# Two sequences through eleven stages: a turn loop in lockstep, and the same work unrolled and merged by virtual time

## The chip, the core and the metric

The kernel runs on one core of a Trainium2 chip. The metric is device time in microseconds (us) of one execution; the kernel before takes 2258.46 us (median of 3 runs, 2257.38 to 2260.18). Engines in the rows below: PE is TensorE's matmul, PEld its weight load, DVE is VectorE, ACT is ScalarE, POOL is GpSimdE, SP is the sync engine, which here issues all transfers.

## What is computed

The input is 8 sequences of 256 tokens with 128 features, in float32. Eight layers follow each other, each as x = layernorm(x + layer(x)); no sequence needs another one.

```python
x = L0_attn_x                                    # (8, 256, 128)
x = _layernorm(x + _L0_attn_ref(x, ...))         # linear attention, elu + 1
x = _layernorm(x + _L0_ffn_ref(x, ...))          # 8 experts, 128 -> 512 -> 128, the best one counts
x = _layernorm(x + _L1_attn_ref(x, ...))         # 16 heads of 8, rotary, softmax
x = _layernorm(x + _L1_ffn_ref(x, ...))          # 2 inner layers: local attention (8 heads of 64) + gated FFN
x = _layernorm(x + _L2_attn_ref(x, ...))         # 8 heads of 16, second-order Taylor attention
x = _layernorm(x + _L2_ffn_ref(x, ...))          # ternary weights, 512 hidden, silu gate, two gelus
x = _layernorm(x + _L3_attn_ref(x, ...))         # 16 heads of 64, tanh / cos / sin, causal
x = _layernorm(x + _L3_ffn_ref(x, ...))          # shared expert + 8 routed ones, top 2
```

## The kernel before

The program names the stages l0 to l7 after these layers; l3 (the two inner layers) is run twice, each time as an attention and a feed-forward part. All engines run the same outer loop: `with pe.Fori(0, TURNS) as c`, and likewise for the other engines, TURNS = 4. A turn takes two sequences (STREAMS = 2), numbered s = 0 and 1, through all stages. Each sequence has its own buffers: activations x, res, xT, scratch scr and opr in SBUF, and four banks P[s][0..3] of PSUM. Weights that don't fit at once are shared by both sequences: region_a holds l1's weights and then l5's, region_b l3's and then l7's. The sync engine (line 460 on) reloads a region when both sequences have passed the stage that used it, stores x at the turn's end and then loads the next x.

Inside a turn the order is written by hand for each engine. Most stages run in lockstep: each step is done for s = 0 and then for s = 1 (`for s in S2: ...`), so while the other engines work for one sequence PE works for the other. l1 and l7, the two layers with experts, run whole for s = 0 and then whole for s = 1. In l1 and l7 PE alternates up-projections (`up`) and down-projections (`down`); an up-projection's result is read by ScalarE and VectorE, a down-projection's by VectorE.

The steps that the prediction speaks of: l2's rows, where for each of 4 groups of heads i and 4 quarters j PE makes scores into bank 0 (`l2_scores`), VectorE takes their maxima (`l2_maxes`, line 1594), and the next scores wait for that; after four, PE transposes the maxima (`l2_max`) and VectorE copies them (`l2_max_rows`, lines 1603 and 1604); beside them run `l2_shifted` (PE), `l2_exps` (ScalarE) and `l2_values` (PE). l3's heads: `l3_scores` (PE), `l3_mask` (VectorE, line 1676), `l3_exp` (ScalarE, line 1220), `l3_turn` (PE), `l3_keep_pT` (VectorE), `l3_values` (PE), with an opening before them in which queries and keys are normed and rotated on ScalarE, VectorE and GpSimdE; PE waits for the end of that at line 712. `normed` (line 1463) ends each layernorm. All matmuls go through one helper, so most of them have line 500.

A wait counts events of a semaphore over the turns. `Signal.at(turn, k)` gives the count, here with the loop's register as turn:

```python
def at(self, turn, k=0):
    return turn * self.track.total + (self.track.before + self.offset + k + 1)
```

Each engine executes its instructions strictly in the program's order; a step that waits holds those behind it.

Of the kernel before, what the change touches and what calls it, by code (L numbers as in the profile page):

```python
# [222 lines left out]


def build(nc, x_in, small_in, l1_in, l3_in, l5_in, l7_in, const_in, constr_in, out, links):
    with ExitStack() as ctx:
# [201 lines left out]
        class Links:  # L428


            def __init__(self, name, eng, turn):
                self.name, self.eng, self.turn, self.n = name, eng, turn, 0

            def __call__(self, ins):
                ins.then_inc(chain[self.name], 1)
                self.n += 1
                self.eng.wait_ge(chain[self.name], self.turn * links[self.name] + self.n)

            def close(self):
                if links[self.name] != max(self.n, 1):  # L440
                    raise ValueError(f"LINK {self.name} {max(self.n, 1)}")
# [5 lines left out]
        def _(sp):  # L447
# [13 lines left out]
            with sp.Fori(0, TURNS) as c:  # L461

# [9 lines left out]
                for s in S2:  # L472
                    sp.wait_ge(x_ready[s], x_ready.at(c, X_OF[6]))
                sp.dma_start(region_a[:, 0:N_L1W], l1_in).then_inc(s_wa, 16)
                for s in S2:
                    sp.wait_ge(x_ready[s], x_ready.at(c, n_x - 1))
                    sp.dma_start(out[2 * c + s, :, :].rearrange("(t p) d -> p t d", p=128), x[s][:, :, :]
                                 ).then_inc(out_done[s], 16)

                    sp.wait_ge(out_done[s], out_done.at(c, 15))  # L480
                    load_x(c + 1, s)
            for s in S2:
                sp.wait_ge(x_in_done[s], x_in_done.per_turn * (TURNS + 1))
            sp.wait_ge(s_wa, 32 * TURNS + 16)
# [7 lines left out]
        def _(pe):  # L492
# [4 lines left out]
            with pe.Fori(0, TURNS) as c:  # L497

                def mm(out_, lhsT, rhs, start=True, stop=True):
                    return pe.matmul(out_, lhsT, rhs, start=start, stop=stop)  # L500

                def transpose_x(s, k, src=x, ready=None):

                    if ready is not None:
                        pe.wait_ge(ready[s], ready.at(c))
                    if k == 0:
                        pe.wait_ge(x_in_done[s], x_in_done.at(c, 15))
                        pe.wait_ge(x_ready[s], x_ready.at(c, -1))
                    else:
                        pe.wait_ge(x_ready[s], x_ready.at(c, k - 1))  # L510
                    for t in range(2):
                        ins = pe.transpose(P[s][0][:, 128 * t:128 * t + 128], src[s][:, t, :], ident)  # L512
                    ins.then_inc(xTp[s], 1)

                def transposed(s, k):
                    pe.wait_ge(xT_ready[s], xT_ready.at(c, k))

                def l0_project(s):
                    ins = mm(P[s][1][:, 0:256], W("l0_w", 0, 128), xT[s][:, :])
                    for t in range(2):  # L520
                        ins = mm(P[s][2][:, 256 * t:256 * t + 256], xT[s][:, 128 * t:128 * t + 128], W("l0_w", 128, 384))
                    ins.then_inc(l0_qkv[s], 1)

                def l0_state(s):
                    pe.wait_ge(l0_qk[s], l0_qk.at(c))
                    pe.wait_ge(l0_v_in[s], l0_v_in.at(c))
                    pe.wait_ge(l0_ones[s], l0_ones.at(c))
                    for t in range(2):
                        ins = mm(P[s][3][:, 0:129], l0_r[s][:, 1, 128 * t:128 * t + 128], l0_v[s][:, t, 0:129], t == 0, t == 1)
                    ins.then_inc(l0_kv[s], 1)  # L530

                def l0_read(s):
                    pe.wait_ge(l0_kvs_in[s], l0_kvs_in.at(c))
                    for t in range(2):
                        ins = mm(P[s][1][:, 129 * t:129 * t + 129], l0_r[s][:, 0, 128 * t:128 * t + 128], l0_kvs[s][:, 0:129])
                    ins.then_inc(l0_out[s], 1)

                def l1_logits(s):
                    for t in range(2):
                        ins = mm(P[s][3][:, 8 * t:8 * t + 8], xT[s][:, 128 * t:128 * t + 128], W("l1_gate"))  # L540
                    ins.then_inc(l1_lg[s], 1)

                def l1(s):
                    w1 = region_a[:, 0:E0 * F0].rearrange("p (e f) -> p e f", e=E0)
                    w2 = region_a[:, E0 * F0:N_L1W].rearrange("p (e f d) -> p e f d", e=E0, f=4)
                    pe.wait_ge(s_wa, n_wa * c + 16)

                    def up(n):
                        e, p = divmod(n, 2)
                        if n >= 3:  # L550
                            m = n - 3
                            reader = l1_hd if m % 2 else l1_ha
                            pe.wait_ge(reader[s], reader.at(c, m // 2))
                        for f in range(2):
                            ins = mm(P[s][n % 3][:, 256 * f:256 * f + 256],
                                     w1[:, e, 128 * (2 * p + f):128 * (2 * p + f) + 128], xT[s][:, :])
                        ins.then_inc(l1_z[s], 1)

                    def down(e):
                        pe.wait_ge(l1_ha[s], l1_ha.at(c, e))  # L560
                        pe.wait_ge(l1_hd[s], l1_hd.at(c, e))
                        if e == 0:
                            pe.wait_ge(l1_mask[s], l1_mask.at(c))
                        else:
                            pe.wait_ge(l1_acc[s], l1_acc.at(c, e - 1))
                        for t in range(2):
                            for f in range(4):
                                ins = mm(P[s][3][:, 128 * t:128 * t + 128],
                                         ex_h[s][:, e % 2, f, 128 * t:128 * t + 128], w2[:, e, f, :], f == 0, f == 3)
                        ins.then_inc(l1_y[s], 1)  # L570

                    up(0)
                    up(1)
                    for e in range(E0):
                        if e + 1 < E0:
                            up(2 * e + 2)
                            up(2 * e + 3)
                        else:
                            pe.wait_ge(l1_mask[s], l1_mask.at(c))
                            pe.wait_ge(l1_hd[s], l1_hd.at(c, e - 1))  # L580
                            for t in range(2):
                                ins = pe.transpose(P[s][1][0:8, 128 * t:128 * t + 128], ex_mk[s][:, t, :], ident)
                            ins.then_inc(l1_mTp[s], 1)
                        down(e)
                    pe.wait_ge(l1_mT[s], l1_mT.at(c))
                    pe.wait_ge(l1_acc[s], l1_acc.at(c, E0 - 1))
                    for t in range(2):
                        ins = mm(P[s][3][:, 128 * t:128 * t + 128], ex_mT[s][0:8, 128 * t:128 * t + 128], W("l1_b2", rows=8))
                    ins.then_inc(l1_y[s], 1)

                def l2_down(s):
                    mm(P[s][1][:, 0:256], W("l2_down"), xT[s][:, :]).then_inc(l2_ct[s], 1)
                    mm(P[s][2][:, 0:256], W("l2_kr"), xT[s][:, :])
                    mm(P[s][2][:, 256:512], W("l2_krs"), xT[s][:, :]).then_inc(l2_kp[s], 1)

                def l2_up(s):
                    pe.wait_ge(l2_cts[s], l2_cts.at(c))
                    mm(P[s][3][:, 0:256], W("l2_qr"), at_ct[s])
                    mm(P[s][3][:, 256:512], W("l2_qrs"), at_ct[s])
                    mm(P[s][0][:, 0:256], W("l2_qc"), at_ct[s])  # L600
                    mm(P[s][0][:, 256:512], W("l2_kc"), at_ct[s]).then_inc(l2_qp[s], 1)
                    for t in range(2):
                        ins = mm(P[s][1][:, 128 * t:128 * t + 128], at_ct[s][:, 128 * t:128 * t + 128], W("l2_v"))
                    ins.then_inc(l2_v[s], 1)

                def stack(s, full):
# [10 lines left out]
                def l2_scores(s, i, j):  # L617

                    if j == 0:
                        pe.wait_ge(l2_qm[s], l2_qm.at(c, i))  # L620
                        if i:
                            pe.wait_ge(l2_mu[s], l2_mu.at(c, i - 1))
# [328 lines left out]
                for s in S2:  # L951
                    transpose_x(s, 0)
# [1257 lines left out]
```

## Time and profile before

| | |
|---|---|
| median of 3 runs | 2258.46 us (2257.38 to 2260.18) |
| span of the profiled execution | 2253.1 us |
| PE busy | 1815.1 us, 81% |
| PE weight load busy | 1465.9 us, 65% |
| VectorE busy | 1127.6 us, 50% |
| ScalarE busy | 921.1 us, 41% |
| GpSimdE busy | 302.1 us, 13% |
| mean granted clock of TensorE | 0.890 |

The span is the time from the first to the last instruction of one profiled execution. Busy times of the engines overlap. The granted clock is 1 when TensorE has its full 2.4 GHz and 0.5 when it has 1.2 GHz; a mean lies between. A stretch of the span is named by its start and end in us from the span's start.

### The profile page before, as it was taken

The numbers are of one execution on the slowest core, as the hardware profiler recorded it, in microseconds if no ns is written. First come the engines' busy times: TensorE is split into PE (matmuls) and PEld (weight loads), VectorE is DVE, ScalarE is ACT, GpSimd is POOL, SyncE is SP. The second block draws the span as 40 slices with busy tenths as digits, with TensorE's granted clock in tenths as the row PEclk, the third lists the DMA queues.
The fourth block names the chain that finished last, engine by engine and source line by source line (L and its number), as shares of the span: only waits on it lengthen the run. The fifth ranks groups of instructions, "written<-read, shape, count | busy, mean of one in ns | idle before, by whom it ended". The sixth has DMA issues, their size and how long they took to land.

```text
span 2253.1 us, 33694 instructions
## 1 busy us (share of the span) xinstructions
PE 1815.1 (81%) x11536; PEld 1465.9 (65%) x11536; DVE 1127.6 (50%) x3260; ACT 921.1 (41%) x2584; POOL 302.1 (13%) x295
## 2 busy tenths in 40 slices
PE   6886877989788687798978967778887786787898
PEld 5774765758677466675867745657676774575667
DVE  4456563255445666325545566632454456653345
ACT  1154554243215555433312555543331246454333
POOL 0004131000000422000000043200000004310000
PEclk9987987999899898799989989879898998887999
DMA  5100001010110000110011000011001100001100
GB/s 240 52 1 1 1 1 64 28 48 6 63 52 1 1 1 1 64 57 19 6 63 52 1 1 1 1 64 75 1 7 62 52 1 1 1 1 64 75 1 10
DMA packets 8099, 69.90 MB, mean 31 GB/s; under 512 B 624, under 2 KB 5232, under 8 KB 5360
## 3 DMA queue, kind: packets, MB, share of 16 engines
q1 hardware_dynamic: 7920, 67.63, 7.6%
q8 instruction: 98, 1.61, 0.3%
q14 instruction: 81, 0.66, 0.1%
HBM read 66.58 MB, written 1.05 MB: 30 GB/s over the span
## 4 chain that ended last, share of the span: by engine, by line
PE 50%; issue 25%; DVE 12%; POOL 6%; ACT 6%; DMA 1%; DVEq 0%; POOLq 0%; SPq 0%; ACTq 0%
PE P L500 47%; POOL tiny L2025 2%; POOL rstd L2011 2%; ACT scr L1258 1%; DVE tiny L1594 1%; PE P L512 1%; POOL scr L2033 1%; PE P L730 1%; DVE scr L1666 1%; ACT opr L1157 1%; DVE x L1463 1%; POOL scr L425 1%; ACT opr L1249 1%; DVE scr L1809 1%; DVE stats L1451 1%
## 5 line engine op out<-in xcount | busy, mean ns | idle before, releaser
L500 PE MATMUL P<-scr 128*32 128x256 f32 (+4 forms) x2112 | 267.2, 349 | 17.2 <-ACT scr L1258 8.2
L2011 POOL TENSOR_TENSOR rstd<-ve,const 128x2 f32<-128x2 f32 x80 | 56.9, 711 | 1524.0 <-DVE ve L1457 1501.8
L500 PE MATMUL P<-opr 128*128 128x256 f32 (+1 forms) x896 | 211.0, 333 | 45.6 <-ACT opr L1164 33.9
L500 PEld LDWEIGHTS P<-scr 128*128 128x128 f32 (+2 forms) x2112 | 183.8, 153 | 71.8 <-issue 21.0
L500 PEld LDWEIGHTS P<-opr 128*128 128x128 f32 x896 | 159.7, 218 | 93.0 <-issue 46.1
L500 PE MATMUL P<-xT,region_a 128*128 128x256 f32 x640 | 164.2, 409 | 0.2 <-DVE scr L1785 0.2
L500 PEld LDWEIGHTS P<-region_a,scr 128*128 128x128 f32 x1152 | 138.7, 192 | 19.5 <-issue 7.8
L500 PE MATMUL P<-region_a,scr 128*128 128x128 f32 x1152 | 141.6, 276 | 11.6 <-DVE res L1537 4.6
L500 PE MATMUL P<-xT,region_b 128*128 128x256 f32 x576 | 144.6, 396 | 2.7 <-DVE scr L1856 2.7
L1676 DVE CUSTOM_DVE_ANT_0 scr<-P,const,tiny 128x128 f32<-128x128 f32 (+1 forms) x256 | 92.6, 414 | 100.9 <-PE P L500 100.9
L500 PEld LDWEIGHTS P<-xT,region_a 128*128 128x128 f32 x640 | 128.2, 208 | 18.3 <-DVE scr L1785 0.6
L1220 ACT ACTIVATE scr<-scr,tiny 128x128 f32<-128x128 f32 (+1 forms) x256 | 113.5, 445 | 60.2 <-DVE tiny L1676 59.9
L500 PE MATMUL P<-region_b,scr 128*128 128x128 f32 (+1 forms) x1024 | 129.8, 276 | 6.3 <-DVE res L1866 6.3
L500 PEld LDWEIGHTS P<-region_b,scr 128*128 128x128 f32 (+1 forms) x1024 | 126.3, 191 | 12.7 <-DVE res L1866 3.9
L500 PE MATMUL P<-region_b,shT 128*128 128x512 f32 x192 | 107.3, 710 | 31.0 <-DVE scr L1644 19.0
L500 PE MATMUL P<-scr,qTm 128*128 128x128 f32 (+1 forms) x512 | 110.7, 366 | 17.0 <-ACT scr L1212 16.7
L512 PE MATMUL P<-const,x 128*128 128x128 f32 x160 | 38.6, 330 | 103.9 <-DVE x L1463 63.3
L1131 ACT ACTIVATE scr<-P,small 128x256 f32<-128x256 f32 x128 | 53.6, 470 | 167.0 <-PE P L500 167.0
L500 PE MATMUL P<-opr,constr 128*128 128x256 f32 x512 | 107.6, 308 | 16.9 <-DVE scr L1585 16.0
L500 PEld LDWEIGHTS P<-xT,region_b 128*128 128x128 f32 x576 | 108.3, 199 | 19.5 <-DVE scr L1856 6.5
L2025 POOL TENSOR_TENSOR tiny<-tiny,const 128x8 f32<-128x8 f32 (+1 forms) x48 | 106.9, 2242 | 92.9 <-DVE tiny L1631 92.9
L500 PE MATMUL P<-scr,region_a 128*128 128x256 f32 x512 | 111.8, 379 | 0.0
(194 smaller groups left out, 3234.8 us busy)
## 6 DMA issues: line engine op xcount, KB each, us to landing
region_a<-in_l SPq DMA_DIRECT2D x5, 4096.0 KB, 12.5
region_b<-in_l SPq DMA_DIRECT2D x4, 3456.0 KB, 11.7
region_b<-in_l SPq DMA_DIRECT2D x4, 3114.0 KB, 10.2
region_a<-in_l SPq DMA_DIRECT2D x4, 2816.0 KB, 10.4
small<-in_small SPq DMA_DIRECT2D x1, 2588.0 KB, 23.6
const<-in_const SPq DMA_DIRECT2D x1, 1304.5 KB, 6.4
region_b<-in_constr SPq DMA_DIRECT2D x1, 1280.0 KB, 9.1
x<-in_x SPq DMA_DIRECT2D x10, 128.0 KB, 2.2
```

Source lines behind the costliest of these rows:

```text
L425: ins = engine.tensor_tensor(b[:, :, k, :], q[:, :, 1 - k, :], sin, ALU.mult)
L500: return pe.matmul(out_, lhsT, rhs, start=start, stop=stop)
L512: ins = pe.transpose(P[s][0][:, 128 * t:128 * t + 128], src[s][:, t, :], ident)
L730: ins = pe.transpose(P[s][h % 2][:, 128 * b:128 * b + 128], l3_sm[s][:, h % 2, 128 * b:128 * b + 128], ident)
L1131: ins = nc.scalar.activation(ex_h[s][:, e % 2, f, :], P[s][2 * e % 3][:, 256 * f:256 * f + 256], ACT.Relu, bias=W("l1_b1", 4 * e + f, 4 * ...
L1157: nc.scalar.mul(qmask[s][i], f32(qst[s]), C(name, i, i + 1)).then_inc(done[s], 1)
L1220: ins = nc.scalar.activation(b, b, ACT.Exp, scale=-1.0, bias=tiny[s][:, a + t:a + t + 1], accum_out=tiny[s][:, 128 + 8 * t + h:129 + 8 * t ...
L1249: nc.scalar.copy(dst[:, 2 * (n % 2):2 * (n % 2) + 2, :], P[s][n][:, :].rearrange("p (j n) -> p j n", j=2)).then_inc(l4_stin[s], 1)
L1258: nc.scalar.activation(at_p[s][:, j, :], P[s][n % 2][:, :], ACT.Square, scale=0.25 * 0.5 ** 0.5, bias=C("root_half")).then_inc(l4_sq[s], 1)
L1676: ins = v.tensor_tensor_reduce(l3_sm[s][:, h % 2, lo:hi], P[s][h % 2][:, lo:hi], C("band", lo, hi), inverses(s, t, 0)[:, h:h + 1], 3.0e38, ...
L2011: g.tensor_tensor(rstd[s][:, :], ve[s][:, :], C("mhalf", 0, 2), ALU.pow).then_inc(rstd_ready[s], 1)
L2025: g.tensor_tensor(tiny[s][:, 32 + a:32 + b], tiny[s][:, a:b], C("mhalf", 0, b - a), ALU.pow).then_inc(l3_rn[s], 1)
```

## The change

The loop over turns is unrolled on every engine; the turn is now a Python number for each sequence, `turn[s]`, so every wait has a constant. Each engine's work for one sequence is written as one generator per stage, which yields a virtual time (us within the stage) before each step. `weave` runs both sequences' generators through all four turns and always takes the step that is due first, so that the steps of the two are merged into one order per engine. PLAN gives the stages' virtual lengths, 370 in a turn, and the second sequence begins LAG = 60 later. The steps themselves, their waits, their buffers and their instructions stay. The sync engine keeps its order; its last turn no longer loads l1's weights and x for a turn that doesn't come. The count of chained instructions per turn (LINKS) isn't needed any more.

The core of the diff, cut:

```diff
+L1_END, L2_HEADS, L2_END, L3_HEADS, L6_HEADS, L7_END = 31.5, 13, 38, 16, 11, 27
+PLAN = (("l0", 0, 12), ("l1", 1, 35), ("l2", 2, 50), ("l3a", 3, 50, 0), ("l3f", 4, 15, 0), ("l3a", 3, 50, 1), ("l3f", 4, 15, 1),
+        ("l4", 5, 34), ("l5", 6, 27), ("l6", 7, 52), ("l7", 8, 30))
+LAG = 60
+def weave(turn, stages):
+    def stream(s):
+        begin = LAG * s
+        for turn[s] in range(TURNS):
+            for _, which, length, *layer in PLAN:
+                for at in stages[which](s, *layer):
+                    yield begin + at
+                begin += length
+    going = [stream(s) for s in range(STREAMS)]
+    due = [next(g) for g in going]
+    while going:
+        n = due.index(min(due))
+        step = next(going[n], None)
+        if step is None:
+            del going[n], due[n]
+        else:
+            due[n] = step
...
-            with sp.Fori(0, TURNS) as c:
-
+            for c in range(TURNS):
...
-                for s in S2:
-                    sp.wait_ge(x_ready[s], x_ready.at(c, X_OF[6]))
-                sp.dma_start(region_a[:, 0:N_L1W], l1_in).then_inc(s_wa, 16)
+                if c + 1 < TURNS:
+                    for s in S2:
+                        sp.wait_ge(x_ready[s], x_ready.at(c, X_OF[6]))
+                    sp.dma_start(region_a[:, 0:N_L1W], l1_in).then_inc(s_wa, 16)
...
-
-                    sp.wait_ge(out_done[s], out_done.at(c, 15))
-                    load_x(c + 1, s)
+                    if c + 1 < TURNS:
+                        sp.wait_ge(out_done[s], out_done.at(c, 15))
+                        load_x(c + 1, s)
...
-            with pe.Fori(0, TURNS) as c:
...
+            turn = [0] * STREAMS
...
+                up(0)
+                up(1)
+                for e in range(E0):
+                    yield 2 + 3.5 * e
+                    if e + 1 < E0:
+                        up(2 * e + 2)
+                        yield 2 + 3.5 * e + 1.75
+                        up(2 * e + 3)
...
+                    down(e)
...
+                for i in range(4):
+                    for j in range(4):
+                        yield L2_HEADS + 4.5 + 5 * i + j
+                        l2_shifted(s, i, j)
+                        if i < 3:
+                            l2_scores(s, i + 1, j)
+                    yield L2_HEADS + 4.5 + 5 * i + 4
+                    if i < 3:
+                        l2_max(s, i + 1)
+                    l2_values(s, i)
...
+            def pe_l3a(s, L):
...
+                for h in range(LH + 2):
+                    yield L3_HEADS + 3 * h
+                    if h < LH:
+                        l3_scores(s, L, h)
+                    if 0 < h <= LH:
+                        l3_turn(s, L, h - 1)
+                    if h > 1:
+                        l3_values(s, L, h - 2)
...
+            weave(turn, (pe_l0, pe_l1, pe_l2, pe_l3a, pe_l3f, pe_l4, pe_l5, pe_l6, pe_l7))
```

ScalarE, VectorE and GpSimdE are written in the same way, each with its own nine generators and the same `weave` at its end.

## Rows read from the trace of the kernel before

**Rows 1.** The page: the span, and the engines' busy time and instructions.

```profile
span 2253.1 us, 33694 instructions
...
PE 1815.1 (81%) x11536; PEld 1465.9 (65%) x11536; DVE 1127.6 (50%) x3260; ACT 921.1 (41%) x2584; POOL 302.1 (13%) x295
```

**Rows 2.** Stretches of turn 2: l0, l1, l2, l3a, l3f, l3a, l3f, l4 to l7 (start:end, length, busy, clock).

```profile
574.90:588.00 13.10, 6.95 (x31) 5.16 (x29) 7.86 (x30) 2.22 (x7) 1.47 (x2) 0.89 0.50 214
588.00:660.00 72.00, 64.01 (x409) 57.93 (x408) 31.66 (x110) 15.25 (x37) 2.55 (x4) 0.95 0.00 1
660.00:740.00 80.00, 67.91 (x600) 55.96 (x600) 44.79 (x100) 34.25 (x60) 3.74 (x7) 0.87 0.10 37
740.00:812.00 72.00, 54.69 (x316) 42.03 (x316) 46.77 (x133) 40.05 (x173) 25.75 (x17) 0.86 0.00 1
812.00:827.00 15.00, 11.44 (x60) 9.22 (x60) 7.16 (x23) 6.46 (x13) 2.11 (x3) 0.89 0.00 0
827.00:897.00 70.00, 52.98 (x317) 41.43 (x316) 46.26 (x131) 41.28 (x173) 26.26 (x18) 0.88 0.00 1
897.00:912.00 15.00, 10.71 (x41) 7.72 (x40) 6.33 (x20) 6.59 (x13) 3.02 (x5) 0.77 0.00 1
912.00:961.00 49.00, 35.08 (x332) 27.26 (x331) 16.61 (x67) 20.76 (x36) 5.44 (x10) 0.78 0.19 73
961.00:1004.00 43.00, 41.61 (x202) 36.27 (x203) 7.98 (x24) 14.15 (x29) 0.77 (x2) 0.97 0.00 1
1004.00:1071.00 67.00, 55.61 (x284) 37.27 (x282) 32.61 (x69) 26.59 (x63) 2.07 (x3) 0.92 0.16 63
1071.00:1134.50 63.50, 52.93 (x303) 46.53 (x304) 32.25 (x114) 22.79 (x47) 1.54 (x4) 0.92 0.06 16
```

**Rows 3.** Waits: PE (line) for an engine (line): us in total, times, longest.

```profile
PE P L712 <- DVE scr L1666: 83.5, 8, 11.9
PE P L512 <- DVE x L1463: 63.3, 28, 4.3
...
PE P L512 <- DMA x<-in_x: 14.1, 3, 4.8
```

**Rows 4.** Timeline, l2's rows: start, us, engine, line, operation, count, idle before.

```profile
696.78 0.64 PE L500 MATMUL P<-opr 128*128 128x256 f32 x4
697.22 1.29 DVE L1594 TENSOR_REDUCE tiny<-P 128x2 f32<-128x512 f32 x2 [0.36 <-PE P L500]
...
698.43 0.40 DVE L1603 CAST opr<-P 4x256 fp32r<-4x256 f32 x1
...
707.93 0.40 DVE L1603 CAST opr<-P 4x256 fp32r<-4x256 f32 x1
```

**Rows 5.** Timeline, l1's experts on PE: one down-projection, one pair of up-projections.

```profile
632.61 1.95 PE L500 MATMUL P<-region_a,scr 128*128 128x128 f32 x16
...
634.40 1.89 PE L500 MATMUL P<-xT,region_a 128*128 128x256 f32 x8
...
636.13 1.95 PE L500 MATMUL P<-region_a,scr 128*128 128x128 f32 x16
```

**Rows 6.** Timeline of the sync queue: l3's weights, second and third load.

```profile
572.85 0.35 SPq L465 DMA_DIRECT2D region_b<-in_l  x1
...
1132.38 0.35 SPq L465 DMA_DIRECT2D region_b<-in_l  x1
```

**Rows 7.** Groups by line, ScalarE: first and last of eight groups of table loads.

```profile
L1314 ACT ACT_TABLE_LOAD x12 | 15.4, 1283 | 0.2
...
L1291 ACT ACT_TABLE_LOAD x4 | 5.1, 1283 | 0.1
```

**Rows 8.** The page: instruction queues (packets, MB, share); l1's weights (count, KB, us to land).

```profile
q8 instruction: 98, 1.61, 0.3%
q14 instruction: 81, 0.66, 0.1%
...
region_a<-in_l SPq DMA_DIRECT2D x5, 4096.0 KB, 12.5
```

More of the change, by code:

```diff
@@ L436, in __call__ @@
                 self.n += 1
[L437 to L441, printed above, removed]
+                self.eng.wait_ge(chain[self.name], self.n)
         block = ctx.enter_context(nc.Block())
@@ new lines, in mm, with transpose_x @@
+            def mm(out_, lhsT, rhs, start=True, stop=True):
+                return pe.matmul(out_, lhsT, rhs, start=start, stop=stop)
+            def transpose_x(s, k, src=x, ready=None):
+                if ready is not None:
+                    pe.wait_ge(ready[s], ready.at(turn[s]))
+                if k == 0:
+                    pe.wait_ge(x_in_done[s], x_in_done.at(turn[s], 15))
+                    pe.wait_ge(x_ready[s], x_ready.at(turn[s], -1))
+                else:
+                    pe.wait_ge(x_ready[s], x_ready.at(turn[s], k - 1))
+                for t in range(2):
+                    ins = pe.transpose(P[s][0][:, 128 * t:128 * t + 128], src[s][:, t, :], ident)
+                ins.then_inc(xTp[s], 1)
@@ L538, in l1_logits @@
[L538 to L553, printed above, removed]
-                        for f in range(2):
[L555 to L604, printed above, removed]
@@ new lines, in stack @@
+            def stack(s, full):
+                for w, (hi, lo, names) in enumerate(((0, 1, ("sel_kh", "sel_kl")), (2, 3, ("sel_qh", "sel_ql")))):
+                    for b in range(2):
+                        bank = P[s][2 * w + b]
+                        for j in (2 * b, 2 * b + 1):
+                            o = bank[:, 256 * (j % 2):256 * (j % 2) + 256]
+                            mm(o, CR(names[0], j), parts[s][:, hi, :], True, False)
+                            ins = mm(o, CR(names[1], j), parts[s][:, lo, :], False, True)
+                        ins.then_inc(full[s], 1)
@@ new lines, in l2_scores @@
+            def l2_scores(s, i, j):
+                if j == 0:
+                    pe.wait_ge(l2_qm[s], l2_qm.at(turn[s], i))
+                    if i:
+                        pe.wait_ge(l2_mu[s], l2_mu.at(turn[s], i - 1))
+                else:
+                    pe.wait_ge(l2_su[s], l2_su.at(turn[s], 4 * i + j - 1))
+                for t in range(2):
+                    ins = mm(P[s][0][:, 256 * t:256 * t + 256], qmask[s][i][:, j, 128 * t:128 * t + 128], kst[s][:, j, :])
+                ins.then_inc(l2_s[s], 1)
@@ L1387, in _ @@
[L1387 to L1401 removed]
+                        yield 13 + 5 * i + j
@@ L1424, in _, with act_l7 @@
+                    l6_keep_o(s, p)
+            def act_l7(s):
+                yield 0
+                keep_xT(s, 10)
+                yield from l7_silu(s, range(4))
+                l7_sigmoid(s)
+                yield from l7_silu(s, range(4, 2 * E3))
+            weave(turn, (act_l0, act_l1, act_l2, act_l3a, act_l3f, act_l4, act_l5, act_l6, act_l7))
         @block.vector
@@ new lines, in _, with spreads @@
+            turn = [0] * STREAMS
+            link = Links("dve", dve)
+            def spreads(s):
+                for t in range(2):
+                    ins = v.bn_stats(stats[s][:, t, :], res[s][:, t, :])
+                link(ins)
+                settle(dve)
+                for t in range(2):
+                    ins = v.bn_aggr(mv[s][:, t, :], stats[s][:, t, :])
+                link(ins)
+                v.tensor_scalar(ve[s][:, :], mv[s][:, :, 1], LN_EPS, None, ALU.add).then_inc(var_ready[s], 1)
@@ new lines, in normed, with norm @@
+            def normed(s, n):
+                dve.wait_ge(rstd_ready[s], rstd_ready.at(turn[s], n))
+                for t in range(2):
+                    ins = v.tensor_scalar(x[s][:, t, :], res[s][:, t, :], mv[s][:, t, 0:1], rstd[s][:, t:t + 1],
+                                          ALU.subtract, ALU.mult)
+                ins.then_inc(x_ready[s], 1)
+            def norm(n, total=None):
+                for s in S2:
+                    if total:
+                        total(s)
+                    spreads(s)
+                for s in S2:
+                    normed(s, n)
@@ new lines, in l1_relu @@
+            def l1_relu(s, e):
+                dve.wait_ge(l1_z[s], l1_z.at(turn[s], 2 * e + 1))
+                if e >= 2:
+                    dve.wait_ge(l1_y[s], l1_y.at(turn[s], e - 2))
+                for f in range(2):
+                    ins = v.tensor_scalar(ex_h[s][:, e % 2, 2 + f, :], P[s][(2 * e + 1) % 3][:, 256 * f:256 * f + 256],
+                                          W("l1_b1", 4 * e + 2 + f, 4 * e + 3 + f), 0.0, ALU.add, ALU.max)
+                ins.then_inc(l1_hd[s], 1)
@@ new lines, in l1_add @@
+            def l1_add(s, e):
+                dve.wait_ge(l1_y[s], l1_y.at(turn[s], e))
+                if e:
+                    dve.wait_ge(l1_acc[s], l1_acc.at(turn[s], e - 1))
+                for t in range(2):
+                    y = P[s][3][:, 128 * t:128 * t + 128]
+                    if e < E0:
+                        ins = v.scalar_tensor_tensor(out=res[s][:, t, :], in0=y, scalar=ex_mk[s][:, t, e:e + 1],
+                                                     in1=(res if e else x)[s][:, t, :], op0=ALU.mult, op1=ALU.add)
+                    else:
+                        ins = v.tensor_tensor(res[s][:, t, :], y, res[s][:, t, :], ALU.add)
+                ins.then_inc(l1_acc[s], 1)
@@ new lines, in l2_vals @@
+            def l2_vals(s):
+                dve.wait_ge(l2_v[s], l2_v.at(turn[s]))
+                dve.wait_ge(l2_xb[s], l2_xb.at(turn[s]))
+                for t in range(2):
+                    ins = v.tensor_tensor(at_v[s][:, t, :, 0:DH1],
+                                          P[s][1][:, 128 * t:128 * t + 128].rearrange("p (h d) -> p h d", h=H1),
+                                          W("l2_vb").rearrange("p (h d) -> p h d", h=H1), ALU.add)
+                ins.then_inc(l2_vs[s], 1)
@@ L1996, in _, with dve_l7 @@
+            def dve_l7(s):
+                yield from l7(s)
+                yield L7_END
+                spreads(s)
+                yield L7_END + 2
+                normed(s, 9)
+            weave(turn, (dve_l0, dve_l1, dve_l2, dve_l3a, dve_l3f, dve_l4, dve_l5, dve_l6, dve_l7))
         @block.gpsimd
```

2587 lines of the change are left out of this document (1295 added, 1292 removed).

## The prediction

> **What bounds the kernel now.** I read the page's busy shares first [rows 1]: TensorE (PE) is busy in 81% of the span, no other engine in more than half of it. That is a mean over unlike stages, so I cut one turn into its stages with the view of stretches [rows 2]. A turn takes 559.5 us, the distance between two loads of the layer-3 weights [rows 6]; four turns and 13.3 us of start make 2251 of the span of 2253.1. The median of the runs shown, 2258.46, is 5.4 us above the span; I make the sum against the span and add 5.4.
>
> In each row of [rows 2] look at PE busy and at the granted clock. Busy time at half clock counts double, so I take busy x clock as the work at full clock, for both sequences: l0 6.2, l1 60.8, l2 59.1, l3 attention 47.0 and 46.6, l3 feed-forward 10.2 and 8.2, l4 27.4, l5 40.4, l6 51.2, l7 48.7: 405.8 us a turn. Of the 559.5 us PE is idle 105.7 and loses 48.1 to the half clock. This 153.7 is all that a better order can win on PE. Where it lies: l1, l5 and l7 are nearly solid (64.0 of 72, 41.6 of 43, 52.9 of 63.5), l0, l3, l4 and the opening of l2 and l6 are not. The list of waits agrees: PE's longest are for l3's rotated queries and keys, 83.5 us in 8 waits, and for a normed x, 63.3 in 28 [rows 3].
>
> **Removed: the loop.** The loop's branch and register-valued counts go. I cost this at nothing: PE's only wait at a turn's end that the trace names is for x, 4.8 us at the longest [rows 3]. Unrolled code is not fetched more often either: the two instruction queues moved 1.61 and 0.66 MB [rows 8], 67 bytes for each of the 33694 executed instructions of [rows 1], so the loop body was already fetched anew each turn. The Trainium skill (Runtime: NRT & Kernel Launch, section Instruction fetch mechanics) says that a taken branch whose target is outside the fetched pages stalls the engine until it is fetched; by that the unrolling would win something at three turn ends, but no row here shows such a stall. The last turn also loses its reload of l1 weights and the two reloads of x: 2 us at the end.
>
> **Moved: everything else.** Before, both sequences stand in the same stage, and l1 and l7 run one sequence after the other. After, the order on each engine is by the planner's virtual time: a turn is 370 virtual us (12, 35, 50, 50, 15, 50, 15, 34, 27, 52, 30), and the second sequence is 60 behind. The engines still work strictly in the order written, so a step of one sequence that waits holds the other's next step too. Virtual time is no time: PE alone needs 405.8 for 370. I therefore go through the cycle in seven windows of the first sequence's virtual time, and give each three numbers: PE's work of both (stage work of one sequence, half of the above, spread evenly over its virtual length); what the same work takes before (half of each stage's length in [rows 2], in the same shares); and what I take.
>
> - 0 to 60 (l0, l1, opening of l2, beside l6 and l7): PE 80, before 104, taken 92.
> - 60 to 107 (rest of l2, opening of l3, beside l0 and l1): PE 60, before 79, taken 74.
> - 107 to 157 (l3 attention beside l2): PE 52, before 74, taken 73.
> - 157 to 222 (l3 beside l3): PE 56, before 86, taken 83.
> - 222 to 287 (l4, l5 beside l3): PE 62, before 90, taken 83.
> - 287 to 321 (l6 beside l4): PE 31, before 47, taken 42.
> - 321 to 370 (l6, l7 beside l5, l6): PE 65, before 80, taken 68.
>
> PE's sum is 406, before 560, taken 515. How I chose: in the first and the last window a sequence that keeps PE solid (an expert is 1.95 down and 1.89 up, 3.5 us a round [rows 5]) stands beside one full of waits, so I go about half way to PE's bound or further. In the middle, heads stand beside heads. There a sequence alone is slow: a row of l2 is four times scores, then a maximum, then the next scores into the same bank, 0.44 from the scores to the reduction and 0.65 for it [rows 4], about 1.15 with the hand-over, and 1.4 for turning the maxima: 6.0 us or more, where the planner gives it 5. Before, the two sequences' rows together take 9.5 us (698.43 to 707.93 [rows 4]): they already hide in each other. Apart, each sequence's row costs at least 6.0, so the overlap won elsewhere is mostly given back, and I stay near the old time. The bound on the other side: the windows cannot beat their own longest chain. By half to three quarters of the pair's length in [rows 2], a sequence needs alone some 13, 36, 58, 53, 15, 53, 15, 35, 27, 43, 29 for its stages; the windows then cannot go under 80, 60, 60, 68, 68, 35, 65, or 436 a turn.
>
> **Smaller terms, inside these bounds.** ScalarE's tables: before, 48 loads in eight groups, 1283 ns each [rows 7], 12 a turn. In the merged order l6's and l7's functions fall between l5's, l0's and l3's of the other sequence; going through the planner's times I count 19 to 21. 7 to 9 more are 9 to 12 us a turn on an engine that is busy 41% of the time: nothing if they fall into its idle time, all of it if each stands before a waited-for exponential; I take a quarter, 3 us, contained in the 515. This speaks against the change, and so does the Trainium skill (ScalarE: Activation LUTs, sections What ACT_TABLE_LOAD costs and Table sets: the hidden batching unit), which says to batch by table set and puts a switch at about 2.7 us with its drain; by that, an estimate, the extra loads would be 19 to 24 us a turn. The rows have 1283 ns, and the sum uses that. **Sync queue:** the shared weight regions are reloaded when both sequences have left a stage; the shortest slack in the plan is 22 virtual us (l1's weights, asked for at 348, used at 382), against 12.5 us to land [rows 8]: hidden, and if the second sequence slips by more than 10 us the excess stalls both. **x:** before, only one sequence's out and in is exposed, up to 4.8 us [rows 3]; after, both stand in the middle of the other's work, 0 to 10 us a turn; 5 is in the 515. VectorE and GpSimdE get the same instructions; VectorE's 282 us a turn leave room as a whole, though l2 beside l3 asks it for (44.8 + 46.8) / 2 = 46 us [rows 2] in a window of 73.
>
> **The sum.** 4 x 515 = 2060. Start 13. In the first turn the first sequence runs its first 60 virtual us alone: 66 in place of 92, so -26. At the end the second runs its last 60 alone, rest of l6 and l7: +55. Out +2. Span 2104, with 5.4 outside **2110**, 6.6% below the median. With the chain bound of 436, 1744 + 13 - 14 + 55 + 2 + 5 = 1805; with the old 560, 2240 + 13 - 38 + 55 + 2 + 5 = 2277.
>
> **Rivals.**
> 1. **The planner's lengths hold**, stretched only where PE is full: 430 to 475 a turn, 1780 to 1960. For it: PE is idle or at half clock for 153.7 us a turn. Against it: l2's row, 6.0 against a planned 5, and each engine's strict order.
> 2. **Slower: the two orders block each other.** Place: l2's rows and l3's heads. Each of the four steps of an l2 row may queue behind one block of l1 on PE (1.9 us [rows 5]), so a row of 6.0 becomes 13.6; the two sequences then take 27 for what takes 9.5 now. I have about 9 a row in my windows; 4.6 more x 4 rows x 2 sequences is 37 a turn. About 1 us more on each of l3's 32 heads makes 69: 584 a turn, 2370. It decides against the change once a row takes some 13 us or a turn 555.
> 3. **Nothing gained:** the old pairing hides as much as the new, 545 to 560 a turn: 2230 to 2280.
> That the change doesn't do what it says I exclude: the order is fixed in the program.
>
> **How the numbers follow.** Forecast (480 to 543 a turn, 1980 to 2230) 0.48; planner's lengths 0.22; blocking (2280 to 2450) 0.24; nothing gained 0.06. 0.2% (4.5 us) is about what a measurement of this kernel can tell from no change. Faster: 0.48 + 0.22 and a third of the last, 0.72; within 0.2%: 0.03; slower 0.25. The range reaches to the cases on both sides until some 0.2 is out: 1900 to 2330.
>
> **What would show it.** A turn (between loads of l3's weights) of 515, mean clock over 0.92, PE busy over 85%. If the planner holds: under 475 and l2's rows near 6 us. If blocking: rows over 12 us, VectorE and ScalarE idle behind waits of the other sequence, clock no better than 0.89. Table loads near 19 a turn check my reading of the order. I would be wrong most easily in windows three and four, for which the trace shows no pairing like theirs.

## The result and the profile after

The changed kernel takes **2346.3 us** (median; 2341.9 to 2347.4), the kernel before on the same chip 2257.9: ratio 1.0385, 95% interval 1.037 to 1.040. I forecast 2110, 6.6% faster, in a range up to 2330. It is 3.9% slower, on the other side and just outside the range.

The page of the changed kernel, span, busy line and the two instruction queues; it answers to [rows 1] and [rows 8]:

```profile
span 2344.7 us, 31161 instructions
...
PE 1844.0 (79%) x11536; PEld 1477.3 (63%) x11536; DVE 1096.5 (47%) x3260; ACT 951.4 (41%) x2602; POOL 291.1 (12%) x295
...
q8 instruction: 93, 1.52, 0.3%
q14 instruction: 58, 0.48, 0.1%
```

The same 11536 matmuls keep PE busy for 29 us more than in [rows 1]. Most of this is not the clock: laid over the trace's record of the granted clock, PE is busy at 1.2 GHz for 353 us before and for 367 after, and half of these 14 us, 7, is what the lower clock costs. Why the same matmuls take the other 22 us is not shown. The rest of the 92 us by which the span grew, 63 us, is idle time of PE.

The sync queue of the changed kernel, l3's weights; it answers to [rows 6]:

```profile
660.30 0.41 SPq L488 DMA_DIRECT2D region_b<-in_l  x1
1237.06 0.41 SPq L488 DMA_DIRECT2D region_b<-in_l  x1
1813.88 0.41 SPq L488 DMA_DIRECT2D region_b<-in_l  x1
```

A turn takes 576.8 us instead of 559.5. Four of them are 2307 of the span of 2344.7; start and end make 37.5 (I had taken 44).

The view of stretches of the changed kernel, turn 2, cut where my seven windows are cut: from the first sequence's start to the second's, to the second's l2, its l3, its second l3 layer, its l4, its l5, and to the first's next start. The columns are those of [rows 2]:

```profile
1141.10:1239.60 98.50, 86.96 (x511) 73.61 (x510) 47.35 (x158) 29.38 (x63) 4.67 (x8) 0.93 0.03 8
1239.60:1320.00 80.40, 67.52 (x496) 53.97 (x495) 43.59 (x117) 28.76 (x83) 9.41 (x10) 0.95 0.08 35
1320.00:1411.40 91.40, 69.92 (x474) 57.81 (x474) 42.20 (x113) 35.69 (x87) 8.07 (x8) 0.80 0.08 32
1411.40:1500.20 88.80, 65.73 (x376) 51.44 (x376) 52.29 (x154) 48.52 (x186) 27.61 (x21) 0.87 0.00 1
1500.20:1601.10 100.90, 73.04 (x452) 57.73 (x452) 38.85 (x136) 45.38 (x129) 19.30 (x21) 0.88 0.05 18
1601.10:1640.30 39.20, 28.84 (x223) 19.39 (x222) 15.79 (x40) 20.79 (x42) 0.70 (x1) 0.87 0.11 46
1640.30:1718.00 77.70, 66.89 (x356) 53.81 (x356) 32.23 (x98) 29.86 (x65) 2.19 (x4) 0.96 0.15 58
sum 576.90, PE 458.90 PEld 367.75 DVE 272.30 ACT 238.38 POOL 71.95; mean PE 65.56 PEld 52.54 DVE 38.90 ACT 34.05 POOL 10.28
```

Look at the third and the fifth row. In the third (l3's attention beside l2) PE is busy 69.9 of 91.4 us, and the clock is at 0.80, the lowest of the turn. By the same reckoning as in the prediction (busy x clock) the turn holds 411.7 us of work, 118.0 of idle time and 47.2 lost to the half clock. Before it was 405.8, 105.7 and 48.1. (The mean clock of a stretch counts its idle time too. Taken from the clock's record over busy time alone, the work is 414 and before 409, the loss 45 both times.) The merged order as a whole recovered nothing of the 153.7 us that lay open.

### The profile page after: what moved, and what is told of

It is laid out like the page before. It is cut to its first block, busy times and chain, and to the rows that moved or that the text cites. A ratio compares the mean times of both kernels' runs of the same rounds, so it can differ in the third digit from the quotient of the medians.

```text
span 2344.7 us, 31161 instructions
## 1 busy us (share of the span) xinstructions
PE 1844.0 (79%) x11536; PEld 1477.3 (63%) x11536; DVE 1096.5 (47%) x3260; ACT 951.4 (41%) x2602; POOL 291.1 (12%) x295
## 4 chain that ended last, share of the span: by engine, by line
PE 64%; DVE 17%; ACT 10%; issue 6%; POOL 3%; DMA 1%; DVEq 0%; POOLq 0%; SPq 0%; ACTq 0%
PE P L523 59%; DVE tiny L1662 3%; PE P L761 2%; POOL tiny L2134 1%; ACT scr L1266 1%; DVE scr L1744 1%; PE P L743 1%; PE P L535 1%; ACT opr L1203 1%; ACT scr L1304 1%; ACT opr L1210 1%; DVE stats L1515 1%; DVE scr L1734 1%; DVE x L1527 1%; POOL rstd L2120 1%
## 5 line engine op out<-in xcount | busy, mean ns | idle before, releaser
L523 PE MATMUL P<-scr 128*128 128x64 f32 (+4 forms) x2112 | 286.6, 344 | 27.4 <-ACT scr L1304 15.3
L523 PE MATMUL P<-opr 128*128 128x256 f32 (+1 forms) x896 | 224.8, 337 | 66.8 <-DVE tiny L1662 25.3
L523 PEld LDWEIGHTS P<-scr 128*128 128x128 f32 (+2 forms) x2112 | 195.9, 157 | 97.8 <-issue 24.5
L1744 DVE CUSTOM_DVE_ANT_0 scr<-P,const,tiny 128x128 f32<-128x128 f32 (+1 forms) x256 | 96.8, 415 | 185.8 <-PE P L523 184.6
L523 PE MATMUL P<-scr,qTm 128*128 128x128 f32 (+1 forms) x512 | 137.5, 405 | 41.2 <-ACT scr L1258 35.8
L523 PE MATMUL P<-region_b,scr 128*128 128x128 f32 (+1 forms) x1024 | 143.0, 289 | 31.5 <-DVE res L1935 14.1
L1889 DVE TENSOR_TENSOR scr<-P,const 128x384 f32<-128x384 f32 x128 | 70.2, 556 | 160.5 <-PE P L523 160.1
L1662 DVE TENSOR_REDUCE tiny<-P 128x2 f32<-128x512 f32 x128 | 88.7, 693 | 120.0 <-PE P L523 119.3
L523 PE MATMUL P<-opr,constr 128*128 128x256 f32 x512 | 120.6, 336 | 16.2 <-DVE scr L1834 11.8
L523 PEld LDWEIGHTS P<-xT,region_a 128*128 128x128 f32 x640 | 115.1, 193 | 24.9 <-ACT xT L1160 6.8
L523 PEld LDWEIGHTS P<-scr,qTm 128*128 128x128 f32 x512 | 86.6, 237 | 56.1 <-ACT scr L1258 43.1
```

Source lines behind the costliest of these rows:

```text
L1662: v.tensor_reduce(m_tok[s][:, :, j], P[s][0][:, :].rearrange("p (t k) -> p t k", t=2), X, ALU.max).then_inc(l2_su[s], 1)
L1744: ins = v.tensor_tensor_reduce(l3_sm[s][:, h % 2, lo:hi], P[s][h % 2][:, lo:hi], C("band", lo, hi), inverses(s, t, 0)[:, h:h + 1], 3.0e38, ...
L1889: v.tensor_tensor(l6_at[s][:, h % 4, :], P[s][h % 2][:, 0:384], C("tri"), ALU.mult).then_inc(l6_atd[s], 1)
```

## The experiments

| run | what it is | us | span | PE busy | PE idle | clock |
|---|---|---|---|---|---|---|
| before | | 2256.8 to 2257.9 | 2253.1 | 1815.1 | 438.0 | 0.890 |
| after | lag 60 | 2346.3 | 2344.7 | 1844.0 | 500.7 | 0.894 |
| e1 | before, loop unrolled | 2248.4 | 2251.2 | 1811.6 | 439.6 | 0.892 |
| e2 | lag 0 | 2206.6 | 2204.9 | 1801.7 | 403.2 | 0.880 |
| e3 | lag 30 | 2431.9 | 2430.1 | 1896.3 | 533.8 | 0.882 |
| e4 | lag 85 | 2556.4 | 2554.4 | 1927.5 | 626.9 | 0.865 |
| e9 | lag 58 | 2396.6 | 2394.5 | 1879.4 | 515.1 | 0.878 |
| e6 | lag 55 to 65 | 2200.9 | 2199.1 | 1798.8 | 400.3 | 0.908 |
| e11 | lag 25 to 35 | 2179.8 | 2181.9 | 1810.2 | 371.7 | 0.922 |
| e8 | lag 60, 65 in one stretch | 2296.7 | 2295.3 | 1827.0 | 468.3 | 0.899 |
| e7 | lag 60, one step later | 2325.2 | 2328.7 | 1842.8 | 485.9 | 0.895 |
| e5 | lag 0 to 17 | 2137.7 | 2136.2 | 1801.8 | 334.4 | 0.897 |
| e10 | first sequence alone | 1583.6 | 1581.8 | 1081.3 | 500.5 | 0.791 |

"us" is the median, or the one time of a kernel that was not timed in rounds (e2, e3, e4, e9, e10). Span, busy time and clock are those of the one profiled execution, which can be a few us longer than the median. PE idle is the span less PE busy.

### The loop (e1)

```diff
-            with pe.Fori(0, TURNS) as c:
+            for c in range(TURNS):
```

The same on the other four engines.

> The order of before with only the loop taken out: four turns written one after another, every wait against a constant. If the loop itself costs nothing (the step of the prediction that put it at 0, only the turn's instruction share of about 13 us at the edges changed), this gives 2250 to 2262. If straight-line code costs (instructions fetched once each instead of four times), it gives 2290 or more and explains a good part of the 88 us lost; the l3 loads would stand over 565 us apart instead of 559.5. If the loop's registers and branches held something back, it gives under 2240, and the merge then lost more than 88.

2248.4 us, ratio 0.9963 (0.9949 to 0.9977): 8.4 us less, about 2 to 3 a turn, a little under what I had expected of a loop that costs nothing. With the loop go 2559 of the counted instructions (33694 to 31135); where the time comes from is not shown. So unrolling is not what lost the time: against the unrolled order the merge loses 98 us. (The Trainium skill, Runtime: NRT & Kernel Launch, section Instruction fetch mechanics, lets a taken branch to code that isn't fetched stall the engine; the gain has the sign that this would give, but no row shows the stall.)

### Other lags (e2, e3, e4, e9)

```diff
-LAG = 60
+LAG = 0
```

The others have 30, 85 and 58 there.

> The merged order with the second sequence begun 0 virtual us behind, so that the same stage stands beside itself, as before the change, and l1 and l7 are merged too. If the loss lies in what the 60 us lag puts beside each other (l3's attention beside l2's, l4 and l5 beside l3's), the time comes back to before's or under it: 2180 to 2260. If the loss lies in the merged order as such (planned times that the chip doesn't keep, so that a step waits in its engine's queue behind a step of the other sequence), it stays near after's: 2320 or more.

> The lag halved to 30 virtual us: l2 of the second sequence then stands beside l3's attention of the first for 30 virtual us instead of 50, and l4 begins beside l3's last 30 instead of its last 60. If what stands beside what decides, the time lies between that of lag 0 and after's: 2260 to 2330. If any lag makes the queues block, it is as slow as after, 2330 to 2370.

> The lag raised to 85: l2 of the first sequence stands wholly beside l0 and l1 of the second, l3's attention of the first beside l1 and then for 15 virtual us beside l2, l6 beside l3 and l4, l7 beside l4 and l5. If a dense stage beside a latency-bound one is what pays, this is the best lag: 2240 to 2320. If blocking in the queues decides, 2330 to 2390.

> Lag 58 instead of 60, nothing else: every pairing of stages is the same but for 2 virtual us. If pairing decides, within 10 us of after's 2346. If the order of single steps decides, it can lie as far from it as lag 30 does, to either side: 2300 or less, or 2380 or more.

Lag 0 gives 2206.6, 51 us under before, so merging as such is not what hurts. But 30 and 85 land outside everything that I had written down, 2431.9 and 2556.4: the time does not follow from how long unlike stages stand together. Lag 58, which pairs all stages as lag 60 does, takes 50 us more.

Part of what lag 85 takes lies in table loads. Those of ScalarE, first two groups of the changed kernel (they answer to [rows 7]), then of e4:

```profile
L1364 ACT ACT_TABLE_LOAD x15 | 19.2, 1283 | 0.3
L1284 ACT ACT_TABLE_LOAD x8 | 10.3, 1283 | 0.1
```

```profile
L1364 ACT ACT_TABLE_LOAD x49 | 62.9, 1283 | 0.9
L1331 ACT ACT_TABLE_LOAD x32 | 41.1, 1283 | 0.6
```

All groups together make 56 loads at lag 0, 82 at lag 30, 66 at lag 60, 181 at lag 85: at 1283 ns, 148 us more of ScalarE's time at 85 than at 60. In the chain of work that ended last they make up 1 us at lag 60, 17 at lag 30 and 86 at lag 85, which takes 210 us more than 60. Between 30 and 60 all the added loads together are 21 us of 86. (The Trainium skill, ScalarE: Activation LUTs, section What ACT_TABLE_LOAD costs, puts a switch to another set at about 2.66 us, some 1283 ns of it the load. The load's rows agree, with 1283 ns in every run; the traces of before, after and e4 have 18 ns of idle time before a load and 12 ns behind it, in the median.)

### The same pairing, another order (e6, e11)

The lag becomes a function of the virtual time in the turn, linear between knots. In e6 it stays between 55 and 65:

```diff
-LAG = 60
+KNOTS = (0, 6, 12, 29, 47, 60, 85, 97, 113, 140, 147, 162, 178, 205, 212, 227, 238, 251, 261, 275, 288, 299, 325, 340, 355, 370)
+LAGS = (60.0, 60.0, 60.6, 60.6, 60.6, 63.6, 65, 65, 65, 65, 65, 65, 65, 55, 60.0, 60.0, 60.0, 58.0, 64.4, 59.0, 62.0, 59.4, 55.4, 57.4, 59, 60.0)
+def lag(s, at):
+    return s * float(np.interp(at % KNOTS[-1], KNOTS, LAGS))
-                    yield begin + at
+                    yield begin + at + lag(s, begin + at)
```

> After's order with the lag kept between 55 and 65 virtual us along the whole turn (60 in l0 and l1, 65 from l2's heads to the first half of the second l3 layer, 55 to 64 behind): the same stages stand beside the same stages as in after, only the order of steps that lie within 5 virtual us of each other changes. If the pairing that a lag of 60 makes is what costs (l3's attention beside l2's, l4 and l5 beside l3's), the time stays within 2320 to 2370. If the cost is the fixed order of single steps (a step that isn't ready yet ahead of one that is), it can move far: 2130 to 2250.

The values come from comparing many lag profiles by the durations and waits that the traces show, so e6 and e11 show what a lag near 60 or 30 can give, not what any small shift gives. e11 has the same edit with values between 25 and 35:

```diff
+LAGS = (30.6, 30.6, 30.2, 27.2, 29.0, 29.0, 29.0, 33.0, 34.0, 25, 33.6, 33.6, 34.2, 25.0, 30.4, 33.8, 35.0, 32.6, 28.8, 25, 25.6, 30.6, 27, 25, 25.4, 30.6)
```

> The merged order with the lag kept between 25 and 35 virtual us along the turn, against 30 throughout, which took 2432. The same stages stand beside the same stages as at lag 30; only the order of steps within 5 virtual us of each other changes. If a lag of 30 makes a bad pairing, the time stays near 2432, 2390 to 2450. If the order of single steps decides there as it did near 60 (2346 to 2201), it falls by as much or more: 2100 to 2290.

e6 takes 2200.9 us (ratio to before 0.9753, 0.9736 to 0.9769), e11 2179.8 (0.9652, 0.9636 to 0.9669). No stage of the second sequence lies more than 5 virtual us from where a lag of 60 or 30 puts it; the instructions, waits and buffers are the same; 145 and 252 us are gone. ScalarE loads as many tables in e6 as in after (66), and in e11 as in e3 (82). So the pairing that such a lag makes is not the cause. What changed is which of two neighbouring steps stands first in a queue.

The view of stretches of e6, turn 2, cut at the same seven points:

```profile
1073.70:1166.70 93.00, 84.02 (x504) 72.43 (x504) 46.79 (x157) 29.12 (x63) 4.67 (x8) 0.94 0.03 8
1166.70:1248.50 81.80, 68.73 (x496) 55.47 (x495) 43.64 (x117) 29.50 (x86) 9.42 (x10) 0.92 0.08 35
1248.50:1322.30 73.80, 60.86 (x478) 50.04 (x479) 42.01 (x113) 35.14 (x86) 8.38 (x8) 0.93 0.10 40
1322.30:1406.40 84.10, 63.12 (x374) 49.17 (x372) 55.85 (x160) 47.52 (x185) 29.23 (x22) 0.88 0.00 1
1406.40:1496.50 90.10, 72.33 (x452) 56.19 (x452) 39.54 (x131) 45.18 (x129) 18.63 (x20) 0.89 0.06 21
1496.50:1536.00 39.50, 31.13 (x234) 21.46 (x234) 16.47 (x40) 20.85 (x43) 0.70 (x1) 0.87 0.11 45
1536.00:1611.80 75.80, 65.16 (x351) 52.11 (x352) 31.83 (x97) 29.61 (x64) 2.19 (x4) 0.97 0.15 60
```

The third window falls from 91.4 to 73.8 with the same work (69.92 x 0.80 = 55.9, 60.86 x 0.93 = 56.6): 8.5 us less idle time and 9.7 less lost to the half clock (69.92 x 0.20 = 14.0 against 60.86 x 0.07 = 4.3). The fifth falls from 100.9 to 90.1, nearly all of it idle time (27.9 to 17.8). The two losses come together: over the turn, idle time falls from 118.0 to 92.8 and the half clock's loss from 47.2 to 36.4.

Where the waits went, over the span: after, VectorE's mask of l3 on PE, ScalarE's exponential on that mask, VectorE's product in l6 on PE; then the same three lines of e6, whose numbers are 5 higher:

```profile
DVE scr L1744 <- PE P L523: 184.6, 96, 4.9
...
DVE scr L1889 <- PE P L523: 160.1, 83, 9.0
ACT scr L1266 <- DVE tiny L1744: 159.7, 104, 3.6
```

```profile
DVE scr L1894 <- PE P L528: 137.0, 96, 6.9
DVE scr L1749 <- PE P L528: 112.3, 86, 4.3
ACT scr L1271 <- DVE tiny L1749: 102.8, 84, 3.3
```

How much of PE's idle time is order alone can be estimated from the traces and the programs: for each gap of PE over 0.1 us, the time for which the other sequence's next instruction in PE's program had every event that it waits for (the ends of the instructions that signal them), but stood behind the waiting one. Of the gaps' sum, the start left out, this is 242 of 480 us in after, 145 of 380 in e6, 37 of 380 in e2, 75 of 312 in e5, and 100 of 416 in e1. From after to e6 the gaps lose 100 us, and such time loses 97. (Counted only as far as the steps that stand ready would fill a gap, it is 202, 124, 33, 65 and 78, and loses 78.) What is left, gaps in which nothing stood ready there, is 238 us in after, 235 in e6 and 237 in e5, against 317 in e1: by this estimate the merge at lag 60 did shorten the waits that it was meant to fill, and its order gave that back.

### One stretch, one step (e8, e7)

```diff
-                    yield begin + at
+                    yield begin + at + (5 if s and 85 <= (begin + at - LAG) % 370 < 178 else 0)
```

> After with one stretch of the second sequence 5 virtual us later on every engine: its virtual us 85 to 178 (l2's end, the first l3 layer, the opening of the second); lag 60 everywhere else. The same stages stand beside each other. If the order of single steps decides, part of the 145 us that lags of 55 to 65 gave comes with this stretch alone, which holds the window that my prediction missed most (l3's attention beside l2's, 96.7 us against 73): 2270 to 2310. If pairing decides, 2335 to 2355.

2296.7 us (ratio 1.0170, 1.0152 to 1.0187): 50 us less than after by one stretch. It did not come where I had looked: the third window only went from 91.4 to 89.0, and the turn from 576.8 to 566.4, most of it in the fourth and fifth windows (88.8 to 84.1, 100.9 to 97.3).

e7 moves a single step of PE's queue:

```diff
             def pe_l4(s):
-                yield 3
+                yield 3.5
                 transpose_x(s, 7, l4_xn, l4_xnd)
```

> After with a single step of TensorE's queue put half a virtual us later: the transposition that opens l4 (3 becomes 3.5), so that the second sequence's third l3 projection, planned for the same virtual time, goes ahead of it. In after TensorE stands 8.0 us before that transposition in each turn (four times 8.04 us). If the projections were ready all that while and the wait is pure order, the turn loses 4 to 7 us: 2318 to 2330. If another step then waits in its place and the next stage is as late, 2340 to 2350.

2325.2 us (ratio 1.0298, 1.0281 to 1.0316), 21 us less than after, 5.3 a turn, inside what pure order would give. PE's timeline around that step in after (start, us, engine, line, operation, count, idle before), then in e7:

```profile
1500.65 3.70 PE L523 MATMUL P<-region_b,shT 128*128 128x512 f32 x8 [0.83 <-ACT shT L1226]
1512.40 0.69 PE L535 MATMUL P<-const,scr 128*128 128x128 f32 x2 [8.04 <-DVE scr L1819]
1512.88 3.62 PE L523 MATMUL P<-region_b,shT 128*128 128x512 f32 x4
1516.30 1.28 PE L523 MATMUL P<-xT,small 128*128 128x256 f32 x4
```

```profile
1489.06 3.70 PE L523 MATMUL P<-region_b,shT 128*128 128x512 f32 x8 [0.83 <-ACT shT L1226]
1494.23 1.12 PE L523 MATMUL P<-region_b,shT 128*128 128x512 f32 x2 [1.47 <-ACT P L1238]
1498.29 2.01 PE L523 MATMUL P<-region_b,shT 128*128 128x512 f32 x2 [2.93 <-DVE scr L1712]
1500.81 0.69 PE L535 MATMUL P<-const,scr 128*128 128x128 f32 x2 [0.51 <-DVE scr L1819]
1502.06 2.08 PE L523 MATMUL P<-xT,small 128*128 128x256 f32 x4 [0.56 <-ACT xT L1289]
```

Here the mechanism stands in a few lines. In after both steps were planned for virtual 230; the tie went to the first sequence, whose normed x was not there, and the second sequence's projections stood behind its transposition while PE waited 8.04 us. In e7 they run in that time, each as soon as its own inputs are there. The idle time does not vanish: one wait of 8.04 us becomes four of 1.47, 2.93, 0.51 and 0.56. From the first row shown to l4's own projections (the last) it is 13.00 us instead of 15.65, which is 2.65 of the 5.3; the rest came elsewhere in the turn and was not followed. Nothing else in the program changed.

### One sequence alone (e10)

```diff
-    going = [stream(s) for s in range(STREAMS)]
+    going = [stream(s) for s in range(1)]
```

The sync engine's waits, loads and stores for the second sequence go too.

> The first sequence's four turns alone: the second sequence's steps, loads and outputs are left out, so four of the eight outputs aren't computed. The planned length of a turn is 370. If the planned lengths are right for a sequence that has the engines to itself, this takes 1460 to 1560 us, and what the merge loses is lost between the two sequences. If the planned lengths are too short in themselves (l2's rows 5 us where the trace of after has 9 to 11), a turn alone takes 430 or more: 1720 upward.

1583.6 us, with PE idle for 500.5 us of the span and the clock at 0.791. The second and third load of l3's weights stand 392.6 us apart, and the maxima of l2's rows are copied every 7 us:

```profile
403.97 0.47 SPq L490 DMA_DIRECT2D region_b<-in_l  x1
796.54 0.47 SPq L490 DMA_DIRECT2D region_b<-in_l  x1
```

```profile
490.23 0.41 DVE L1673 CAST opr<-P 4x256 fp32r<-4x256 f32 x1 [0.47 <-PE P L665]
...
497.19 0.41 DVE L1673 CAST opr<-P 4x256 fp32r<-4x256 f32 x1 [0.47 <-PE P L665]
```

The planned 370 is 6% short for a sequence that has the engines to itself, between my two cases and near the first. So the plan's total was fair for a sequence alone; what it could not know is when each step is ready once another sequence uses the same engines.

### A version faster than both (e5)

```diff
-LAG = 60
+LAGS = (2.0, 5, 8, 10, 2.0, 2, 7, 13, 0, 0, 0, 0.6, 0, 0, 0, 0.6, 0.6, 4.4, 3, 9.6, 4, 17, 7, 4, 10, 2.0)
```

Knots and use as in e6.

> The merged order with a lag that changes along the turn: 2 to 13 virtual us in l0 to l2 and from l4 to l7, nearly 0 in l3, so that a stage still stands beside itself but the two sequences' serial beginnings and ends fall apart by a few us. If what matters is only which stage stands beside which, this is lag 0's time, 2190 to 2220. If the order of single steps in the queues matters more, a few us of lag where lag 0 leaves TensorE idle for both sequences at once give 2080 to 2150, the granted clock higher than lag 0's 0.88.

```profile
span 2136.2 us, 31155 instructions
...
PE 1801.8 (84%) x11536; PEld 1450.3 (68%) x11536; DVE 1120.2 (52%) x3260; ACT 947.8 (44%) x2600; POOL 300.1 (14%) x295
```

2137.7 us, ratio to before 0.9469 (0.9453 to 0.9485): the fastest of all, 120 us under before and 209 under after. Against e2 PE is busy just as long (1801.8 and 1801.7) and idle 69 us less. Whether it beats e11 and e6 by its pairing or only by a luckier order is open; more profiles of either kind would be needed.

## Why the prediction was wrong

**The loop: right** within a few us (8.4 gained, I had 0), and so was the reading of the instruction queues: unrolled, they move no more than before, 2.00 MB for 31161 instructions instead of 2.27 for 33694.

**PE's work: nearly right.** 405.8 forecast, 411.7 found. Of the 153.7 us a turn that lay open, the most that any run won is some 30 (e5, 120 us in all), without a change to any step.

**The windows: the step that failed.** What I took, what after measures, and what e6 measures with the same stages in the same windows:

| window | taken | after | e6 |
|---|---|---|---|
| 0 to 60 | 92 | 98.5 | 93.0 |
| 60 to 107 | 74 | 80.4 | 81.8 |
| 107 to 157, l3 beside l2 | 73 | 91.4 | 73.8 |
| 157 to 222, l3 beside l3 | 83 | 88.8 | 84.1 |
| 222 to 287, l4, l5 beside l3 | 83 | 100.9 | 90.1 |
| 287 to 321 | 42 | 39.2 | 39.5 |
| 321 to 370 | 68 | 77.7 | 75.8 |
| sum | 515 | 576.9 | 538.1 |

62 us a turn are missing, 36 of them in the third and fifth windows; four turns make 248, and 2110 + 248 less 11 (start and end, 37.5 for 44, and what lies outside the span, 1.6 for 5.4) is the time measured. I priced each window by which stages stand in it, between PE's bound and the pair's old time. That is the step that failed: the kernel's order was one given order, and I had written that a step that waits holds the other's next step without charging for it in the forecast's windows. What it cost, as far as e6 shows: with the same stages side by side and other steps first, a turn takes 538, so 39 of the 62 us are order. The other 23 lie mainly in the second, fifth and last windows, which take 7 to 8 us more than I took in e6 too; no run near this lag wins them, so whether they are order or the pairing's price stays open. e6's 538 lies inside my forecast's 480 to 543, near its slow end.

**l2's rows: right.** I took about 9 us for one sequence's row. The copies of the maxima in after (VectorE's timeline, it answers to [rows 4]), two rows beside l0 and l1 and three beside l3's heads:

```profile
1246.67 0.41 DVE L1671 CAST opr<-P 4x256 fp32r<-4x256 f32 x1
1255.86 0.41 DVE L1671 CAST opr<-P 4x256 fp32r<-4x256 f32 x1 [0.47 <-PE P L663]
1265.11 0.40 DVE L1671 CAST opr<-P 4x256 fp32r<-4x256 f32 x1
...
1355.01 0.41 DVE L1671 CAST opr<-P 4x256 fp32r<-4x256 f32 x1 [0.47 <-PE P L663]
...
1365.86 0.40 DVE L1671 CAST opr<-P 4x256 fp32r<-4x256 f32 x1
...
1374.71 0.41 DVE L1671 CAST opr<-P 4x256 fp32r<-4x256 f32 x1 [0.47 <-PE P L663]
...
1384.12 0.41 DVE L1671 CAST opr<-P 4x256 fp32r<-4x256 f32 x1 [0.47 <-PE P L663]
```

9.2 and 9.2, then 10.9, 8.9 and 9.4: one sequence's row now takes as long as both took in [rows 4].

**The rivals.** The second, that the two orders block each other, is what happened: over 555 a turn, the clock no better than 0.89, VectorE and ScalarE behind waits. Its price of 2370 was 24 us off, but that is in part luck, as 37 of its 69 us a turn were to come from l2's rows at 13.6 us, and the rows take 9 to 11. Its other place, l3's heads, does show: VectorE's waits for l3's scores rose from 100.9 us (line 1676 before) to 184.6 (line 1744). And part of the blocking lies at the opening of a stage, where I had not looked (l4's first transposition, a wait of 8.0 us a turn). The first rival failed not because the planned lengths are wild, 392.6 for 370 (I had added up 377 for one sequence alone), but because they hold for one sequence.

**Tables, x.** 66 loads, 16.5 a turn, where I had counted 19 to 21 (from 12). PE's waits in after; the last line is its wait for x, which I had at 5 us a turn:

```profile
PE P L535 <- DVE x L1527: 43.8, 15, 4.9
PE P L743 <- DVE scr L1734: 40.0, 8, 5.1
...
PE P L535 <- DVE scr L1819: 32.2, 4, 8.0
...
PE P L535 <- DMA x<-in_x: 22.1, 6, 5.4
```

22.1 us in all, 5.5 a turn, up to 5.4 at once. The line above it is the step that e7 moved. The first two are the waits of [rows 3] that the change was to fill, for a normed x and for l3's rotated queries and keys: they fell from 63.3 and 83.5 us to 43.8 and 40.0. The lag did what was hoped there; the loss came at other steps.

**The chances.** 0.48 on the forecast and 0.24 on blocking left out that the same mechanism decides both: a strict order is either one or the other by details that no sum over stages sees. Lag 58 and e6 lie 196 us apart with the same stages side by side; a range made from stage sums was too narrow on the slow side.

## What to carry to other kernels

When two streams of work are merged into one fixed order per engine, which stages stand side by side tells only what a good order could take; the time of a given order hangs on steps a few us apart, here from 2201 to 2397 us at a lag of about 60. So look, wait by wait, for a step that stands ready behind another stream's step that isn't, and move the one that waits: half a virtual us in one queue took 5.3 us off every turn. Try several lags, and lags that change along the program, before a merge is judged by one.

## What the runs showed of the hardware

The same 11536 matmuls keep TensorE busy for anything from 1799 us (e6, clock 0.908) to 1928 us (e4, clock 0.865). Laid over the clock's record, TensorE is busy at 1.2 GHz for 297 us in e6 and for 515 in e4, so 109 of these 129 us are the lower clock; e4 also idles 227 us more. But the two do not always go together: after idles 63 us more than before, at a clock of 0.894 against 0.890. Nor does the mean clock rank the kernels: e2, at 0.880, has a span 140 us shorter than after, at 0.894.
